# Second attention: maxima 10 heads ahead of the scores instead of 14, the shift row 6 instead of 8

### What is the reference?

```python
def _L1_xattn_ref(x, xf, q_w, q_b, k_w, k_b, v_w, v_b, ln_g, ln_b, tln_g, tln_b):
    ...
    xn = _layernorm(x, ln_g, ln_b)
    xfn = _layernorm(xf, tln_g, tln_b)
    q = (xn @ q_w + q_b).reshape(B, T, H, dh)
    k = (xfn @ k_w + k_b).reshape(B, N, H, dh)
    v = (xfn @ v_w + v_b).reshape(B, N, H, dh)
    att = jnp.einsum('bthd,bnhd->btnh', q, k) / np.float32(np.sqrt(dh))
    w = jax.nn.softmax(att, axis=2)
    y = jnp.einsum('btnh,bnhd->bthd', w, v).reshape(B, T, D)
    return y
...
x = x + _L0_xattn_ref(_layernorm(x, axis=-1), ctx_768, ...)
x = x + _L0_ffn_ref(_layernorm(x, axis=-1), ...)
x = x + _L1_xattn_ref(_layernorm(x, axis=-1), ctx_768, ...)
x = x + _L1_ffn_ref(_layernorm(x, axis=-1), ...)
```

### What was edited?

Two constants of the second attention change. The maxima of a head are made 10 steps ahead of its scores instead of 14, and the turning of a group's maxima, its copy and its DMA are placed 6 steps ahead instead of 8 (the copy on ScalarE 5 instead of 7). The loops begin at `-LEAD_MAX`, so they have four steps fewer. The staging copies of the values on GpSimd are placed by `LEAD_SHIFT` too.

```diff
-        LEAD_MAX, LEAD_SHIFT, LAG_PV, LAG_Y, LAG_YT, LAG_FINISH = 14, 8, 5, 8, 10, 11
+        LEAD_MAX, LEAD_SHIFT, LAG_PV, LAG_Y, LAG_YT, LAG_FINISH = 10, 6, 5, 8, 10, 11
```

### Where does the old version spend its time?

The page is one execution under the profiler, slowest core; times in us unless marked ns, Lnnn a source line. Parts: engine busy times, 40 slices in busy tenths (PEclk is TensorE's granted clock), DMA queues, the critical chain, the costliest instruction groups (busy, mean ns, idle before and its releaser), DMA issues. The chain is left out here.

```text
span 555.5 us, 15413 instructions
## 1 busy us (share of the span) xinstructions
PE 495.9 (89%) x5610; PEld 319.5 (58%) x5610; DVE 474.6 (85%) x1142; ACT 409.1 (74%) x895; POOL 336.0 (60%) x407
## 2 busy tenths in 40 slices
PE   3998999999999997998897999999979999999523
PEld 0456888888888876888772455555423333334202
DVE  3898999999999997648867999998888999997687
ACT  4898999999999995567664555555548888887842
POOL 2686888888888888656641888888644111113212
PEclk9999999999999999899998999999969999999876
DMA  9100000000113110000003510000000000000002
GB/s 208 61 3 3 6 7 8 3 14 7 41 41 86 34 46 17 2 0 2 1 1 42 58 21 18 17 18 19 15 7 14 12 5 3 2 2 4 0 0 76
DMA packets 13840, 12.85 MB, mean 23 GB/s; under 512 B 5116, under 2 KB 11271, under 8 KB 13671
## 3 DMA queue, kind: packets, MB, share of 16 engines
q1 hardware_dynamic: 13766, 11.88, 9.3%
HBM read 7.55 MB, written 1.05 MB: 15 GB/s over the span
## 5 line engine op out<-in xcount | busy, mean ns | idle before, releaser
L517 POOL TENSOR_TENSOR p_lo<-p,p_hi 128x512 f16<-128x512 f32 x123 | 142.2, 1157 | 24.8 <-ACT p L419 20.9
L1586 ACT ACTIVATE arena_v<-wide 128x512 f32<-128x512 f32 x128 | 76.3, 599 | 16.1 <-PE wide L1408 13.4
L1782 DVE TENSOR_REDUCE neg_max<-wide 128x2 f32<-128x512 f32 x128 | 84.1, 684 | 3.0 <-PE wide L1388 1.4
L417 ACT ACTIVATE p_hi<-wide 128x512 f16<-128x512 f32 x128 | 76.5, 598 | 11.2 <-PE wide L350 7.6
L1542 ACT ACTIVATE arena_v<-wide 128x256 f32<-128x256 f32 x128 | 49.2, 384 | 46.5 <-PE wide L1320 23.4
L534 DVE TENSOR_REDUCE neg_max<-wide 128x4 f16<-128x1024 f32 x64 | 78.3, 1224 | 4.7 <-PE wide L328 0.3
L419 ACT ACTIVATE p<-wide 128x512 f32<-128x512 f32 x128 | 77.1, 602 | 0.0
L1711 DVE SCALAR_TENSOR_TENSOR arena_o<-arena_v,gate,wide 128x256 f32<-128x256 f32 x128 | 58.2, 477 | 8.4 <-ACT arena_v L1542 5.9
L369 PE MATMUL wide<-arena_v,p_hi 128*128 128x65 f16 x512 | 54.6, 195 | 3.3 <-POOL p_lo L517 3.3
L373 PE MATMUL wide<-arena_v,p_lo 128*128 128x65 f16 x512 | 54.5, 194 | 0.0
L371 PE MATMUL wide<-arena_v,p_hi 128*128 128x64 f16 x512 | 54.4, 193 | 0.0
(11 more groups left out here) (327 smaller groups left out, 1378.3 us busy)
## 6 DMA issues: line engine op xcount, KB each, us to landing
shift_rows<-neg_max_t SPq DMA_DIRECT2D x128, 0.5 KB
arena_v<-in_f_w SPq DMA_DIRECT2D x8, 256.0 KB, 2.9
arena_o<-ctx_halves SPq DMA_DIRECT2D x12, 128.0 KB
arena_v<-arena_o SPq DMA_DIRECT2D x96, 16.0 KB
out<-xres SPq DMA_DIRECT2D x4, 256.0 KB, 2.4
arena_o<-in_ctx_t SPq DMA_DIRECT2D x1, 768.0 KB, 6.0
xres<-in_x SPq DMA_DIRECT2D x1, 768.0 KB, 10.3
arena_v<-in_ctx_tok SPq DMA_DIRECT2D x4, 192.0 KB, 2.8
```

Source lines behind the costliest of these rows:

```text
L417: nc.scalar.activation(p_hi[:, s % RING, cols], score_bank[s % 2][:, cols], ACT.Exp, scale=SCALE0)
L517: nc.gpsimd.tensor_tensor(p_lo[:, s % RING, cols], p32[:, s % 2, cols], p_hi[:, s % RING, cols], ALU.subtract).then_inc(lo_ready, 1)
L1586: nc.scalar.activation(p1[:, s % RING1, :], score_bank[s % 2][:, :], ACT.Exp, scale=SCALE1).then_inc(p1_ready, 1)
L1782: nc.vector.tensor_reduce(neg_max1[:, g, QT * j:QT * j + QT], max_home(s)[:, :].rearrange("p (q k) -> p q k", q=QT), AX.X, ALU.max, negate ...
```

### How long did it take before?

| what | before |
| --- | --- |
| median of three runs | 557.64 us |
| time of the profiled execution | 557.26 us |
| its span in the trace | 555.5 us |
| PE busy | 495.9 us (89%) |
| DVE busy | 474.6 us (85%) |
| ACT busy | 409.1 us (74%) |
| POOL busy | 336.0 us (60%) |
| maxima, L1782, DVE | 128 x 684 ns = 84.1 us busy, 3.0 us idle before them |
| exponentials, L1586, ACT | 128 x 599 ns = 76.3 us busy, 16.1 us idle before them |
| PE, DVE, ACT busy in the 10 us from 440 us | 10.00, 9.77, 8.44 us |

### Faster or slower?

Change in run time: +1.1%.

The changed kernel takes 563.74 us (median of six executions) against 557.65 us before; the ratio is 1.0107 with a 95% interval of 1.0096 to 1.0119, so it is 1.1% slower, about 6.1 us. One of the six executions took 1600.39 us and is left out of the ratio. The profiled execution took 564.74 us with a span of 563.0 us, about 1 us above the median.

A forecast was written before the change was run, and what follows sets the result against it. TensorE and VectorE were taken as full, 3.02 us per four steps. Ramp saves 2.8 us, full end steps return 0.5, the closed chain loses 10 to 11, statistics some tenths: net about 8.4 slower, 566.0 us, range 561.0 to 570.5.

The forecast's parts named there:

- the ring: Steady groups: maxima read, shift, turn-back, next pair, next maxima, finish, two more maxima form a closed chain; 10 to 11 us lost.
- The ring's length: Steady groups of four steps: the closed chain takes 3.4 us instead of 3.02, 0.35 to 0.4 us more for each.
- the hand-overs: Passing of work between engines within the closed chain of each group: about 0.1 us, an estimate.
- VectorE is full: Steady stretch: VectorE, like TensorE, is full; 2.73 of 3.02 us go to four maxima, the rest to one finish.
- The ramp: Steps holding only maxima: four are removed at 0.70 us each, 2.8 us saved in all.
- Scores alone becoming full steps: At the end: four steps costing 0.63 us become full ones of 0.75, 0.5 us back.
- The last statistics beside maxima: VectorE's last statistics now also fall beside maxima, costing some tenths of a us more.
- The shift row's own path still fits: The shift row's turn, copy and DMA still fit in the six steps, with little to spare.
- The rival: Two banks let TensorE and VectorE slide, maxima are read in time, only the ramp counts: 555.3 us; faster by over 0.2% 0.09.

### Why was the prediction right, and where it was off?

The forecast was 566.0 us in a range of 561.0 to 570.5; the measured time is 563.74 us. The direction and the mechanism were right, and the loss was forecast over a third too large: 8.4 us against 6.1. That the error was no larger is in part luck: the ring was forecast about 3 us too dear, while some 2.4 us of the profiled execution (the half clock and the end of the stage) were not forecast.

The main cause, shown: with maxima 10 ahead and the shift row 6 ahead, TensorE's shift (the turning of the maxima of four heads) asks for maxima that VectorE is just reading, and the turning-back of an output, placed in the same step behind it, waits too. So maxima read, shift, turn-back, next products, next maxima, finish and two more maxima form one ring through both engines. The ring takes 3.21 us a group of four heads where TensorE's own work takes 3.01, and 3.60 against 3.16 us where VectorE also has statistics; 16 steps (four groups) went from 12.18 to 13.25 us. Moving the shift alone one step later took all of the loss away (556.68 us, ratio to the kernel before 0.9986, interval 0.9971 to 1.0001). Putting the turn-back ahead of the shift inside their step did nearly as much (558.52 us, ratio 1.0001, interval 0.9983 to 1.0019). The same ring made in the old kernel, with the shift moved 10 steps ahead and the maxima left at 14, cost 8.4 us (566.03 against 557.60), 6.5 of it between its first and last output copies in the trace (98.26 against 91.72 us).

Point by point:

- **The ring's length.** Forecast as 3.4 us, measured 3.21: this was the mis-sized term. The shift and the turn-back were put at 0.20 + 0.37 = 0.57 us, as they cost in different steps; side by side they take 0.44 from the shift's start to the next pair (459.88 to 460.32). It is not the stop ahead of them that makes them shorter: with the shift row six steps ahead and the maxima at 14, they also stood side by side, nothing stopped TensorE, and they took 0.42 (461.96 to 462.38). The three maxima were put at 0.68 each, 2.04 in all, and take 1.89, since VectorE starts them 0.60 apart when nothing holds it. The finish takes 0.38 instead of 0.3. The next pair and the hand-overs, 0.48 in the forecast, took 0.50; the 0.1 for hand-overs came from no row, and the trace shows 0.03 before the maxima and 0.04 before the shift. Over the first 27 groups the ring cost 7.34 us in place of 10 to 11.
- **"VectorE is full."** This step failed. VectorE showed 19.5 us busy in 20, but in the profile each of its maxima lasts 0.09 us longer (0.69 against 0.60) than it takes until the next can start, so short waits for TensorE did not show. Four maxima 0.60 apart and a finish of 0.38 need 2.78 us of the 3.02 of an ordinary group; there TensorE alone set the pace, and the ring adds 0.20. The statistics take VectorE 0.39 us more: 3.17 in their groups, which is the 3.16 that these took before, so there VectorE was full. In the ring the 0.39 stands whole behind the 3.21, which makes 3.60 and an excess of 0.44. So the excess is not an even 0.35 to 0.4.
- **The ramp.** Four steps with maxima alone fewer were to give 2.8 us. The first score came 2.94 us earlier, 0.37 of which was already there in the stage ahead, so 2.6. Right. In the whole time this gain is barely seen: the changed kernel with its shift one step later has the shorter ramp too, and its 556.68 us against 557.60 is not clear of the noise.
- **Scores alone becoming full steps, 0.5 us back.** Not found. The group of the kernel before that the shorter lead fills again took 2.99 us, hardly less than a full one of 3.01, and the last three groups take 6.47 us in both kernels.
- **The last statistics beside maxima, some tenths.** Right in kind: their averaging, which stood behind the last maxima before, now lies between them, and that group takes 3.74 us instead of 2.99. A further 0.9 us came behind the last copy, which was not forecast: the statistics of the seventh batch came only 5.56 us ahead of the last copy instead of 6.97, and VectorE's normalisation for the last block was not through when the last output came.
- **The shift row's own path still fits.** Right. With the row six steps ahead and the maxima at 14, 16 steps took 12.26 us, and with the shift of the changed kernel moved later still the loss was gone. The row six steps ahead in the old kernel did cost 2.2 us in all (559.78 us), mostly ahead of the first output copy and not by a late row in the steady steps.
- **Missed altogether: the clock.** In the profiled execution TensorE ran at the half clock for about 13.5 us around the start of this stage instead of 10, and the steps from the first score to the first copy took 1.5 us longer, more than half of what the ramp gave. Whether that belongs to the change is not shown: over whole executions the mean granted clock was 0.957 before (median of 25) and 0.956 with the change (median of five), while the profiled ones had 0.963 and 0.958, and their spans differ by 1.4 us more than the medians do.
- **The rival,** that the two banks let the engines slide apart so that the shift finds its maxima read, did not happen: between 425 and 500 us the shift stood 5.8 us waiting for maxima (17 times), and its weight load 13.0 us, against 5.1 for the weight load alone before. The next products stand behind the shift and the turn-back in TensorE's queue, and VectorE was idle 0.36 us a group until the first of them came.

### What carries over to other kernels?

When a lead is shortened, count not only whether the data still comes in time, but which other instructions stand behind the new wait in the same in-order engine, and whether the engine that is waited for needs them in turn; if it does, the wait isn't a delay but a ring, paid in every period. Put work that the other engine doesn't need soon ahead of the wait, or ask one step later. A shorter ramp is worth its few steps once (2.6 us here); 0.2 to 0.4 us in each of 27 groups outweighs it.

### What did the runs show of the hardware?

VectorE's reductions of 0.69 us start 0.60 us apart when their inputs are there. So a VectorE that shows 97% busy had 8% to spare in three groups of four (2.78 of 3.02 us) and nothing in the fourth (3.17 against 3.16).

A shift and a turn-back, both transposes on TensorE, take 0.20 and 0.37 us in different steps and less than the sum when one follows the other: 0.44 us where TensorE had stood still ahead of them, 0.42 where it had not.

The granted clock fell earlier and rose later with the change. Window view of the changed kernel, where the clock falls and where it rises again:

```profile
405.00:406.00 1.00, 0.35 (x2) 0.16 (x3) 1.00 (x4) 0.25 (x1) 0.79 (x2) 1.00 0.00 0
406.00:407.00 1.00, 0.63 (x3) 0.23 (x3) 1.00 (x3) 0.30 (x2) 0.98 (x3) 0.76 0.06 16
407.00:408.00 1.00, 0.91 (x2) 0.50 (x2) 0.38 (x1) 0.00 (x0) 1.00 (x4) 0.50 0.07 18
...
420.00:421.00 1.00, 1.00 (x13) 0.52 (x15) 0.69 (x1) 0.62 (x2) 0.00 (x0) 0.91 0.06 16
```

and of the kernel before:

```profile
407.00:408.00 1.00, 0.55 (x2) 0.30 (x2) 0.74 (x2) 0.28 (x1) 1.00 (x4) 1.00 0.07 19
408.00:409.00 1.00, 0.96 (x5) 0.35 (x4) 0.42 (x1) 0.38 (x1) 1.00 (x3) 0.61 0.05 14
...
418.00:419.00 1.00, 1.00 (x16) 0.47 (x12) 0.49 (x1) 0.52 (x2) 0.00 (x0) 0.77 0.01 2
```

The clock fell from 2.4 to 1.2 GHz after the sparse microseconds at the end of the feed-forward block (PE busy 0.35 and 0.63 of the two microseconds from 405), and rose again while TensorE was wholly busy, later than before. The Trainium skill ("TensorE: Matmul & The Clock Gate", Part 1) says that the throttled level is the default and that activity releases it; the trace agrees, with the fall behind sparse work and the rise within dense work. Over the 25 us from 400 us the mean granted clock was 0.80 before and 0.73 after, that is (1 - 0.73) x 2 x 25 = 13.5 us at the half level instead of 10. The profiled executions of all six kernels stand side by side here:

| kernel | mean granted clock, 400 to 425 us | first score to first copy, us |
| --- | --- | --- |
| before | 0.80 | 7.76 |
| changed, shift one step later | 0.80 | 8.18 |
| changed | 0.73 | 9.27 |
| changed, turn-back ahead of the shift | 0.73 | 9.26 |
| before, shift row 6 ahead | 0.73 | 9.42 |
| before, shift row 10 ahead | 0.66 | 9.20 |

A longer stretch at the half clock goes with 1 to 1.7 us more up to the first copy. That is the size of the 1.1 us by which the row 6 ahead came out above what was expected of it, but these are single executions. Neither what decides the length of the stretch nor whether it is the change's own was isolated.
